# The last batch's output path of a four-batch cross-attention kernel, written as a program of its own

**Profiler page.** How to read it: one execution, slowest core, us unless ns; L and a number is a source line. 1 busy time by engine, 2 the same in 40 slices (tenths; PEclk the granted TensorE clock), 3 DMA queues, 4 the chain that set the end, 5 groups by cost and what they waited for, 6 DMA issues and landing times.

```text
span 351.8 us, 5962 instructions
## 1 busy us (share of the span) xinstructions
PE 282.2 (80%) x2053; PEld 202.6 (58%) x2053; DVE 217.2 (62%) x420; ACT 190.3 (54%) x350; POOL 93.0 (26%) x88
## 2 busy tenths in 40 slices
PE   3671869985988998998979899989879888586765
PEld 2450436842336675764856576658467656386654
DVE  4541785466666859876488688665758532627432
ACT  3441264288546587767365959655385862225330
POOL 2152000312100267640022774200237140015200
PEclk9995698788789999999999999999999999967898
DMA  6129993019127107401730190053200000000000
GB/s 188 16 62 182 126 318 107 2 45 132 59 68 122 38 17 112 109 2 46 89 122 0 45 153 26 0 103 61 89 2 1 2 0 2 30 0 2 0 2 30
DMA packets 21485, 22.06 MB, mean 63 GB/s; under 512 B 2388, under 2 KB 18600, under 8 KB 21464
## 3 DMA queue, kind: packets, MB, share of 16 engines
q1 hardware_dynamic: 20024, 18.37, 27.8%
q10 hardware_dynamic: 1440, 3.41, 2.7%
HBM read 11.02 MB, written 1.05 MB: 34 GB/s over the span
## 4 chain that ended last, share of the span: by engine, by line
PE 34%; issue 26%; ACT 11%; POOL 11%; DVE 11%; DMA 4%; SPq 1%; ACTq 0%; POOLq 0%; DVEq 0%
PE post_ps L463 10%; PE post_ps L467 4%; PE om L535 4%; DVE neg_max L1042 3%; PE pre_ps L450 3%; POOL y_l L1343 3%; PE s L508 3%; PE s L525 2%; POOL ft L1338 2%; ACT probs L810 2%; ACT q_stack L801 2%; DMA k_stack<-kp 2%; PE post_ps L586 2%; POOL ln L1283 1%; ACT y_h L824 1%
## 5 line engine op out<-in xcount | busy, mean ns | idle before, releaser
L1042 DVE TENSOR_REDUCE neg_max<-s 128x1 f32<-128x512 f32 x128 | 83.3, 684 | 26.2 <-PE s L508 25.5
L810 ACT ACTIVATE probs<-s 128x512 f32<-128x512 f32 x128 | 75.3, 598 | 29.4 <-PE s L525 28.6
L508 PE MATMUL s<-k_stack,q_stack 97*128 97x512 bf16 x128 | 49.5, 410 | 22.9 <-DMA k_stack<-kp 14.7
L525 PE MATMUL s<-q_stack,k_stack 109*128 109x256 bf16 x256 | 50.5, 281 | 2.9 <-ACT q_stack L801 2.1
L508 PEld LDWEIGHTS s<-k_stack,q_stack 97*128 97x128 bf16 x128 | 12.3, 98 | 49.4 <-DVE neg_max L1042 25.6
L535 PE MATMUL om<-probs,vals 128*17 128x256 f32 x512 | 35.4, 397 | 0.7 <-ACT probs L810 0.7
L525 PEld LDWEIGHTS s<-q_stack,k_stack 109*128 109x128 bf16 x256 | 20.9, 101 | 17.1 <-ACT probs L810 3.8
L1283 POOL TENSOR_TENSOR ln<-ln,minus_half 128x2 f32<-128x2 f32 x8 | 5.6, 704 | 94.3 <-DVE ln L1006 94.3
L1068 DVE TENSOR_TENSOR y_l<-post_ps,y_h 128x512 fp32r<-128x512 f32 x16 | 10.9, 690 | 31.2 <-ACT y_h L824 31.2
L801 ACT ACTIVATE q_stack<-om 13x1024 bf16<-13x1024 bf16 x16 | 16.3, 1017 | 13.7 <-PE om L515 13.4
L824 ACT ACTIVATE y_h<-post_ps 128x512 fp32r<-128x512 f32 x16 | 9.3, 596 | 26.0 <-PE post_ps L467 20.1
(11 more groups left out here) (226 smaller groups left out, 679.9 us busy)
## 6 DMA issues: line engine op xcount, KB each, us to landing
k_stack<-kp SPq DMA_DIRECT2D x48, 128.0 KB
q_stack<-qp SPq DMA_DIRECT2D x48, 64.0 KB
cx<-in_ctx_dram SPq DMA_DIRECT2D x5, 512.0 KB, 6.3
pcx<-in_ctx_dram ACTq DMA_DIRECT2D x3, 512.0 KB, 3.6
xz<-in_x_dram SPq DMA_DIRECT2D x5, 256.0 KB, 5.2
raw_late<-in_L_xattn_fc_w_dram SPq DMA_DIRECT2D x1, 1024.0 KB, 12.4
raw_late<-in_L_xattn_proj_w_dram SPq DMA_DIRECT2D x1, 1024.0 KB, 12.2
h<-in_x_dram ACTq DMA_DIRECT2D x3, 256.0 KB, 2.4
```

The lines of the kernel that those rows point to most:

```text
L508: pe.matmul(s1[:, s % 2, :], q_stack[0:ROW_MAX, hd, chunk(t)], k_stack[0:ROW_MAX, hd, :], start=True, stop=True).then_inc(s1_full, 1)
L525: mm = pe.matmul(s2[:, s % 2, i * LQ:(i + 1) * LQ], k_stack[:, hd, chunk(k)], q_stack[:, hd, :], start=True, stop=True)
L810: act.activation(probs[:, g % 2, s // 2, k:k + 2, :], s2[:, s % 2, :].rearrange("p (k n) -> p k n", k=2), ACT.Exp).then_inc(s2_free, 1)
L1042: dve.tensor_reduce(neg_max[:, g % 2, s % 2, s // 2:s // 2 + 1], s1[:, s % 2, :], AX.X, ALU.max, negate=True).then_inc(s1_free, 1)
```

**Starting point.**

| what | value |
|---|---|
| time, median of 3 runs | 351.56 us (351.48 to 352.56) |
| the profiled execution's own time | 353.57 us |
| its span | 351.8 us |
| its mean granted TensorE clock | 0.927 of full speed |
| TensorE busy | 282.2 us, 80% of the span |
| VectorE busy | 217.2 us, 62% |
| ScalarE busy | 190.3 us, 54% |
| GpSimd busy | 93.0 us, 26% |
| bytes read from and written to HBM | 11.02 MB, 1.05 MB |

**Reference program.**

```python
def layer0(x, ctx, mask):                 # cross-attention block
    q = layer_norm(x) @ q_w + q_b         # 4 x 256 x 256, in 16 heads
    k, v = ctx @ k_w + k_b, ctx @ v_w + v_b     # 4 x 512 x 256
    attn = softmax(where(mask, q k^T / 4, min))
    hidden = attn v @ cproj_w + cproj_b + x
    y = gelu_tanh(layer_norm(hidden) @ fc_w + fc_b)    # width 1024
    return hidden + y @ proj_w + proj_b

def layer1(h, ctx):                       # one head of width 256, no mask
    q, k, v = h @ w_q.T, ctx @ w_k.T, ctx @ w_v.T
    probs = softmax(q k^T / 16)
    return h + alpha * ((probs v) @ w_o.T)

out = layer1(layer0(x, ctx, mask), ctx)
```

**Change tried.** The output path of batch 3 is no longer run by `post` but by new functions `tail`, on a slot table of its own (`TAIL_AT`). It uses six banks: the attention's own score and output banks and `pre_ps`. Its intermediates lie in the memory of `wq`, `kf`/`kp`, `q_stack`/`k_stack`, `probs`, `zT`, `cx` and the mask. The head outputs are transposed and normalised group by group (O0 to O3), the projection runs in two halves (CPa, CPb). The two folded weights of layer 1 are applied to the context instead of to the queries and to the mixed context: `c2` = `wt` applied to the transposed context (C20, C21, with `wt` the transpose of `wa` by WTH and WTL) and `cw` = context times `wo` (CW0, CW1). G and PC go for this batch; DL then contracts over the 512 context rows with `cw`. The chain from HT to the store runs for each half of the rows separately, and each half is stored by its own DMA. The copy of the head outputs of the last group moves from slot 37 to slot 32 on ScalarE. The loop over batches 1 and 2 is unrolled. The second load of the last context is gone. The slots of batch 2's output path (`LATE_AT`) stay as they were.

The core of the diff (ahead of the four engines' parts: constants and buffers; then SyncE, TensorE, ScalarE, VectorE, GpSimd in this order; the ScalarE and VectorE forms of the single steps are the same copies, subtractions, reductions and additions as in `post`, on the tiles named here):

```diff
-LAST_ORDER = [W_OT, W_OT + 1, W_NT, W_CP, W_CT, W_CT + 1, W_ZT, W_F, W_F + 1, W_F + 2, W_F + 3, W_PJ,
-              W_HT, W_G, W_S, W_S + 1, W_PT, W_PT + 1, W_PC, W_DL]
-LAST_AT = {7: "OT", 8: "NT", 9: "CP", 10: "CT0", 11: "CT1", 12: "ZT", 14: "F0", 15: "F1", 16: "F2",
-           18: "F3", 19: "PJ0", 20: "PJ1", 21: "PJ2", 22: "PJ3", 23: "CX", 24: "HT", 25: "G", 26: "S0",
-           27: "S1", 29: "PT0", 30: "PT1", 31: "PC", 32: "DL"}
+TAIL_AT = {7: "WTH WTL", 8: "C20", 11: "C21", 16: "CW0", 20: "CW1", 24: "O0", 26: "O1", 28: "N0", 32: "O2",
+           33: "CPa O3", 35: "N1 CPb", 40: "ZT", 42: "F0 F1", 44: "F2", 46: "F3", 47: "PJ0", 51: "PJ1 PJ2",
+           53: "PJ3", 54: "HT0", 55: "HT1 S0 S1", 58: "PT0", 60: "PT1", 63: "DL0", 65: "DL1"}
+LAST_SLOT = 70
+
+
+TAIL_USES = (("WTH", 0), ("WTL", 0), ("C20", 0), ("C21", 0), ("CW0", 0), ("CW1", 0), ("O0", 1), ("O1", 2),
+             ("N0", 1), ("O2", 2), ("CP", 0), ("O3", 1), ("N1", 2), ("ZT", 3), ("F0", 4), ("F1", 1),
+             ("F2", 2), ("F3", 5), ("H0", 0), ("H1", 5), ("HT0", 3), ("HT1", 4), ("S0", 1), ("S1", 2), ("PT0", 3),
+             ("PT1", 4), ("DL0", 5), ("DL1", 0))
+TAIL_BANKS = 6
+TAIL_SPLITS = ("C20", "C21", "CW0", "CW1", "N0", "N1", "ZT", "HT0", "HT1", "PT0", "PT1")
...
+        with nc.sbuf_tensor("c2_h", [P, DC, LK], F32R) as c2_h, nc.sbuf_tensor("c2_l", [P, DC, LK], F32R) as c2_l:
+            c2 = c2_h, c2_l
...
+        with nc.sbuf_tensor("cw_h", [P, TK, D], F32R) as cw_h, nc.sbuf_tensor("cw_l", [P, TK, D], F32R) as cw_l:
+            cw = cw_h, cw_l
...
+        with nc.sbuf_tensor("q_stack", [ROWS, H, LQ], BF16) as q_stack, nc.sbuf_tensor("k_stack", [ROWS, H, LK], BF16) as k_stack:
+            pass
+        ft_z = sb("ft_z", [P, 4, 2 * LQ])
+        fx_z = sb("fx_z", [P, 4, 2 * LQ])
+        p1T_z = pair("p1T_z", [P, TK, LQ])
...
+        with nc.sbuf_tensor("probs", [P, 2, GH, TK, LQ], F32) as probs:
+            pass
+        y_z = pair("y_z", [P, FC, LQ])
+        sb("probs_rest", [P, 2 * FC, LQ])
...
+        wt = wv
+        aT_z = zT
+        z2_z = mask_f[:].rearrange("p (t d) -> p t d", t=TQ)
+        probs1_z = cx[:].rearrange("p (t k) d -> p t (k d)", t=TQ)
...
+        tail_banks = [pre_ps[:], s1[:, 0, :], s1[:, 1, :], s2[:, 0, :], s2[:, 1, :], om[:]]
...
-            with eng.Fori(1, B - 1) as b:
+            for b in range(1, B - 1):
...
             def epilogue():
-                sp.wait_ge(h_free, 16 * (B + 1))
+                for t in range(TQ):
+                    bank, count = tail_use(f"DL{t}")
+                    sp.wait_ge(tail_free[bank], count)
+                    sp.dma_start(out[B - 1].rearrange("(p t) d -> p t d", t=TQ)[:, t, :], xz[:, t, :]).then_inc(h_free, 16)
+                sp.wait_ge(h_free, 16 * (B + TQ))
...
+            def tail(step):
+                def open_(name):
+
+                    bank, count = tail_use(name)
+                    if count > 1:
+                        pe.wait_ge(tail_free[bank], count - 1)
+                    elif bank == 0:
+                        pe.wait_ge(pre_free, PRE_USES * B)
+                    elif bank < 3:
+                        pe.wait_ge(s1_free, NS * B)
+                    elif bank < 5:
+                        pe.wait_ge(s2_free, NS * B)
+                    else:
+                        pe.wait_ge(o_done, NG * B)
+                    return tail_banks[bank]
+
+                def ready(name):
...
+                if step in ("WTH", "WTL"):
+                    o = open_(step)
+                    src = wa["HL".index(step[2])]
+                    for c in range(DC):
+                        for k in range(DC):
+                            mm = pe.transpose(o[:, c * D + k * P:c * D + (k + 1) * P], src[:, k, chunk(c)].bitcast(F32), ident[:])
+                    fill(mm, step)
+                elif step in ("C20", "C21"):
+                    c = int(step[2])
+                    o = open_(step)
+                    ready("WTH")
+                    ready("WTL")
+                    fill(product(o, wt, lambda w, k: w[:, k, chunk(c)], cT, lambda v, k: v[:, k, :], DC), step)
+                elif step in ("CW0", "CW1"):
+                    o = open_(step)
+                    for i in range(2):
+                        t = 2 * int(step[2]) + i
+                        mm = product(o[:, i * D:(i + 1) * D], cT, lambda v, k: v[:, k, chunk(t)], wo, lambda w, k: w[:, k, :], DC)
+                    fill(mm, step)
+                elif step[0] == "O":
+                    g = int(step[1])
+                    o = open_(step)
+                    pe.wait_ge(o_done, NG * (B - 1) + g + 1)
+                    for t in range(TQ):
+                        mm = pe.transpose(o[:, chunk(t)], oT[:, g, chunk(t)], ident[:])
+                    fill(mm, step)
+                elif step in ("N0", "N1"):
+                    c = int(step[1])
+                    o = open_(step)
+                    for g in (2 * c, 2 * c + 1):
+                        ready(f"O{g}")
+                    for t in range(TQ):
+                        mm = pe.transpose(o[:, chunk(t)], z2_z[:, t, chunk(c)], ident[:])
+                    fill(mm, step)
+                elif step in ("CPa", "CPb"):
+                    k = "ab".index(step[2])
+                    o = open_("CP") if k == 0 else tail_banks[tail_use("CP")[0]]
+                    ready_high(f"N{k}")
+                    for t in range(TQ):
+                        for i in range(2):
+                            pe.matmul(o[:, t * D:(t + 1) * D], aT_z[0][:, k, chunk(t)], wc[i][:, k, :],
+                                      start=k == t == i == 0, stop=False)
+                    ready(f"N{k}")
+                    for t in range(TQ):
+                        mm = pe.matmul(o[:, t * D:(t + 1) * D], aT_z[1][:, k, chunk(t)], wc[0][:, k, :], start=False,
+                                       stop=k == t == 1)
+                    if k == 1:
+                        fill(mm, "CP")
+                elif step == "ZT":
+                    o = open_(step)
+                    pe.wait_ge(tail_z2, 1)
+                    for c in range(DC):
+                        for t in range(TQ):
+                            mm = pe.transpose(o[:, c * LQ + t * P:c * LQ + (t + 1) * P], z2_z[:, t, chunk(c)], ident[:])
+                    fill(mm, step)
+                elif step[0] == "F":
+                    i = int(step[1])
+                    o = open_(step)
+                    ready_high("ZT")
+                    fill(products([(o[:, j * LQ:(j + 1) * LQ], lambda w, k, f=2 * i + j: w[:, k, chunk(f)], lambda v, k: v[:, k, :])
+                                   for j in range(2)], wf, aT_z, DC, aT_z, lambda: ready("ZT")), step)
+                elif step[:2] == "PJ":
+                    i = int(step[2])
+                    o = [(open_(n) if i == 0 else tail_banks[tail_use(n)[0]])[:, 0:D] for n in ("H0", "H1")]
+                    pe.wait_ge(tail_y_hi, i + 1)
+                    for t in range(TQ):
+                        for k in range(2 * i, 2 * i + 2):
+                            for a in range(2):
+                                pe.matmul(o[t], y_z[0][:, k, chunk(t)], wp[a][:, k, :], start=k == a == 0, stop=False)
+                    pe.wait_ge(tail_y_lo, i + 1)
+                    for t in range(TQ):
+                        for k in range(2 * i, 2 * i + 2):
+                            mm = pe.matmul(o[t], y_z[1][:, k, chunk(t)], wp[0][:, k, :], start=False, stop=k == FC - 1)
+                        if i == 3:
+                            fill(mm, f"H{t}")
+                elif step[:2] == "HT":
+                    t = int(step[2])
+                    o = open_(step)
+                    ready(f"H{t}")
+                    for c in range(DC):
+                        mm = pe.transpose(o[:, chunk(c)], xz[:, t, chunk(c)], ident[:])
+                    fill(mm, step)
+                elif step[0] == "S":
+                    t = int(step[1])
+                    o = open_(step)
+                    ready_high(f"HT{t}")
+                    fill(products([(o, lambda v, k: v[:, k, chunk(t)], lambda v, k: v[:, k, :])], aT_z, c2, DC, aT_z,
+                                  lambda: ready(f"HT{t}")), step)
+                elif step[:2] == "PT":
+                    t = int(step[2])
+                    o = open_(step)
+                    ready(f"S{t}")
+                    for k in range(TK):
+                        mm = pe.transpose(o[:, chunk(k)], probs1_z[:, t, chunk(k)], ident[:])
+                    fill(mm, step)
+                elif step[:2] == "DL":
+                    t = int(step[2])
+                    o = open_(step)
+                    ready_high(f"PT{t}")
+                    fill(products([(o[:, 0:D], lambda v, k: v[:, k, chunk(t)], lambda v, k: v[:, k, :])], p1T_z, cw, TK, p1T_z,
+                                  lambda: ready(f"PT{t}")), step)
...
+            def tail_slot(at):
```

(135 more changed lines are left out.)

167 lines of the change are left out of this document (119 added, 48 removed).

**Forecast.** TensorE was taken to pace the last batch's attention (68.30 of 77 us busy), then one dependent chain to set the end. Chain savings of 19 us and growth of 7: 351.56 - 19 + 7 = 339.6 us, range 334 to 346.

**After the run.** New time over old: 0.9617, so faster.

The changed kernel takes 338.47 us (median of 4 runs, 338.05 to 339.98; a fifth execution took 336.68) against 351.6 us: a ratio of 0.9617, with a 95% interval of 0.9574 to 0.9659, or 13.1 us less. The span of the profiled execution is 337.1 us instead of 351.8, its mean granted TensorE clock 0.944 instead of 0.927. HBM reads fall from 11.02 to 10.50 MB, by the context that is loaded once less.

A forecast was written before the change was run, and what follows sets the result against it.

The forecast's parts named there:

- Earlier start: Behind the last probability products: batch 3's second norm is transposed after 8 us in place of 16.7, 9 us saved.
- GELU: In batch 3's feed-forward: the fourth GELU chunk, read only at 320.83, no longer waits for a buffer, about 2 us saved.
- Layer 1: From residual add to last add: without two products and with row halves overlapping, 10.5 us instead of 18.4, 8 saved.
- Growth of the attention: In the last batch's attention: 10.8 us of added TensorE work, partly filling 8.7 us of idle time, grows it 7 us.
- Counted as nothing: The unrolled loop and the dropped context load: taken to change the time by nothing.
- The way to the other side: Additions block the attention's in-order queues, growing it 14 us; tail saves only 12; about 353.5 us; chance of slower 0.04.

**Why the prediction came out right, and which steps of it were off.**

The main cause of the measured 13.1 us is that the last batch's output path no longer runs as one chain behind everything else, and that its last part is shorter. Between the last probability products and the second norm of batch 3 there were 16.7 us, and now there are 10.8; between the residual add and the last add there were 18.2, and now there are 10.0. Moving batch 3's steps behind batch 2's again, and changing nothing else, took the kernel from 338.47 to 350.25 us; undoing the folded context products lengthened the last stage from 10.0 to 17.9 us and the kernel to 340.58. A smaller part is the granted clock: with products that nobody reads put into TensorE's waits, the old kernel gets 1.9 us faster (349.81 us) with no other change. The prediction of 339.6 us was 1.1 too high. That it came so near is partly luck: two of its terms erred by 3.0 and 3.5 us in opposite directions, one left out the clock, and 1.3 us came from places that it counted as nothing.

**Earlier start, 9 us forecast, 6.0 measured.** The prediction took the second norm of batch 3 to follow 8 us after the last probability products in place of 16.7, with batch 2's remaining products filling waits "instead of standing ahead". That it starts sooner was right; this size was the step that failed: it is 10.8, and batch 2's products do stand ahead. In the changed kernel the transposes of the second norm follow in TensorE's in-order queue straight behind batch 2's last product, with no wait for the norm (start us, us, engine, line, operation, the idle time before and what ended it; the first line is GpSimd making the norm's factor):

```profile
302.30 0.70 POOL L1615 TENSOR_TENSOR ln<-ln,minus_half 128x2 f32<-128x2 f32 x1 [15.57 <-DVE ln L1248]
...
303.75 0.69 DVE L1310 TENSOR_TENSOR y_l<-post_ps,y_h 128x512 fp32r<-128x512 f32 x1 [1.53 <-ACT y_h L1000]
...
304.36 0.73 DVE L1254 TENSOR_SCALAR mask_f<-xz,ln 128x256 f32<-128x256 f32 x2
...
304.83 0.64 PE L505 MATMUL post_ps<-wo_h,y_l 128*128 128x256 f32 x4
...
305.31 0.60 PE L761 MATMUL s<-ident,mask_f 128*128 128x128 f32 x4
```

VectorE had the factor at 303.0 us but applied it only at 304.36, behind the subtraction for batch 2 at 303.75. That delay alone cost little, since the norm was still ready before TensorE was free. Batch 2's own chain is what grew: its last product ends 10.9 us after the last probability products (305.48 from 294.56) where it took 7.6 before (299.06 from 291.51), and its mixed context starts 5.5 us after them instead of 2.1, behind batch 3's transposes and half a projection. 1.2 us of this went at the start, where TensorE's next transposes waited for the last softmax of batch 2's layer 1. Its row maxima were ready at 292.4, but ScalarE does it behind the copy of the last head outputs, which this change moved ahead and which has to wait for the last probability products:

```profile
294.62 0.38 ACT L991 ACTIVATE oT<-om 128x256 f32<-128x256 f32 x1 [2.04 <-PE om L573]
294.90 0.68 ACT L1030 ACTIVATE pcx<-post_ps,stat 128x512 f32<-128x512 f32 x1
```

About 1 us more, in the stage behind, went on ScalarE: the transposes of the second norm end at 305.9, but the copy that empties them starts at 306.89, since ScalarE first waits for batch 2's last add and issues its store (306.50). These costs are read from the trace; no run took the queues' order apart.

With batch 3's steps moved behind batch 2's only from the third head group on, so that nothing is interleaved with batch 2's last steps, this stretch took 16.4 us; with all of them moved, the first two head groups too, 22.1. So the interleaving and the early head outputs carry some 5.6 us each, but the share of the head outputs includes about 2.2 us of clock: batch 2's mixed context takes 4.60 us instead of 3.12, and the second part of batch 3's projection 1.66 instead of 0.99. The old chain was shorter than 22.1 us (16.7): this clock and the 1.2 us of the late softmax, which the old order of ScalarE didn't have, are 3.4 of the 5.4 us between them. The split steps may carry the rest, which was not tried.

**GELU, 2 us forecast, 2.9 measured, and the reason given was not the one that the runs show.** The prediction gave the gain to a fourth buffer for the GELU chunks. The old kernel's ScalarE was indeed idle 0.8 us before the fourth chunk's eviction, until the buffer was free. But the old kernel, with its old buffers, does the whole stage, from the second norm to the residual add, in 19.8 us instead of 22.6 once TensorE is given those idle products and keeps its clock at 1.00; the changed kernel takes 19.7. So the granted clock alone is enough for the gain: it was 0.71 in this stage before, where TensorE came into it out of 2.1 us of waiting for the second norm behind a half-idle stretch, and is 0.91 after. The fourth chunk, which was to be read earlier, is read 12.6 us after the second norm's transposes in the old kernel, 10.3 with the idle products and the old buffers, and 11.0 in the changed kernel. And with the new buffers but batch 3's steps behind batch 2's, the clock is at 0.78 in this stage, and it takes 20.3 us. What the fourth buffer gives by itself was not tried. If it gives something, that is spent again, on the 1 us of the store above and on a wait that the change brings in. The accumulator of the second feed-forward product for the second row half shares a bank with the fourth chunk, and the fourth chunk is emptied behind the high copies of the first two, at 317.1; TensorE is idle until then although the first high copy is there at about 315.8:

```profile
315.13 1.23 ACT L1101 ACTIVATE y_z_h<-fx_z 128x512 fp32r<-128x512 f32 x2 [0.82 <-DVE fx_z L1572]
316.27 0.82 ACT L1087 ACTIVATE fx_z<-om,bf 128x256 f32<-128x256 f32 x2
317.19 0.36 PE L776 MATMUL pre_ps<-wp_h,y_z_h 128*128 128x256 f32 x1 [3.62 <-ACT fx_z L1087]
```

That is read from the trace and not tried.

**Layer 1, 8 us forecast, 8.1 measured.** Right in size and in its two causes, the folded weights and the overlapping row halves. Tying the halves together costs 1.7 us (11.7 instead of 10.0). Undoing the folding costs 7.9 us with the halves kept. Together that is 9.6 us, more than the 8.1 gained: the two are not independent, as the halves meet again at the two whole products that come back. The clock has a part here too: the mixed context, which the folding removes, took 4.61 us in the old kernel's last stage and 4.62 with the folding undone, where it takes 3.12 at the full clock. So about 1.5 of the 8.1 us, and of the 7.9, is what half the clock costs, and the split is rough. The prediction did not say how the 8 splits.

**Growth of the attention, 7 us forecast, 3.5 measured.** This term was mis-sized, for two reasons. TensorE's busy time in the stretch grew by 6.1 us (56.96 to 63.07), not by the 10.8 forecast. Without the folded products and the transposes of the weight it is 57.55, so these take 5.5 us and not 8.6, and what is left for batch 3's early steps is 0.6 us and not 2.2 (the half projection that was counted with them came behind this stretch). The products had been priced at 0.15 us per 256 columns, as an average over a group of eight; in a longer row they start 0.12 us apart. And the new work found room: idle time fell from 8.0 to 5.5 us. With the folded products left out, the kernel takes 334.53 us, 3.9 less than changed, so the growth is theirs.

**Counted as nothing:** the time from the last add to the end fell by 0.8 us, with each half of the rows stored when it is done, and the part ahead of the last attention by 0.5, with the loop unrolled. The last context's second load was in no chain. None of the three was tried alone.

**The way to the other side** (the attention grows by 14 us, the tail saves only 12) was far off, on both counts: it grew by 3.5 and saved 17.8.

**What to carry to other kernels.**

The end of a pipelined kernel is a chain of latencies, and work of the batch before can fill its waits: pull the last batch's steps in between, and move products that don't depend on the chain into the last busy stage, even where that stage has TensorE at 88% busy. Price such an overlap with every engine's in-order queue in it, TensorE's too, since a product, a copy, a store or a subtraction of the other batch will stand ahead of the new chain. Filling TensorE's waits can give a second gain, in the clock of the stage behind (2.8 us in the stage behind the second norm here), and that gain must not be put down to buffers or order.

**What the runs showed of the hardware.**

With not a line changed, executions of the kernel before differ by several microseconds together with their granted clock. Of 13 executions of the kernel before, two had a mean clock of 0.945 and took 348.1 and 348.4 us; the others had 0.917 to 0.930 and took 351.0 to 353.1. At half the clock products of 256 columns start 0.21 us apart, as here in the kernel before, behind its second norm:

```profile
310.41 0.41 PE L463 MATMUL post_ps<-aT_h,wf_l 128*128 128x256 f32 x1
310.62 0.41 PE L463 MATMUL post_ps<-aT_h,wf_h 128*128 128x256 f32 x1
```

and at the full clock 0.12 us apart, as here in the changed kernel:

```profile
300.05 0.28 PE L501 MATMUL post_ps<-y_h,pc_h 128*128 128x256 f32 x1
300.17 0.28 PE L501 MATMUL post_ps<-y_h,pc_l 128*128 128x256 f32 x1
```

The Trainium skill, page "TensorE: Matmul & The Clock Gate", section "Wait — 56ns, not 53.3ns?", has back-to-back products start the number of columns divided by 1.2 GHz apart at the lower level, and divided by 2.4 GHz plus some 2.5 ns at the higher. Worked out from that for 256 columns, as an estimate, these are 213 and 109 ns. The trace agrees at the lower level (0.21 us) and shows about a tenth more at the higher (0.12 us), for these float32r products with a weight load for each.

The start of the kernel varies too, and the granted clock with it. The execution of the kernel with only the later steps moved was granted 1.00 between 45 and 75 us, where the changed kernel was granted 0.83, and came to the last attention 5.8 us earlier, at 220.3 us instead of 226.0. These are the windows, of the changed kernel and then of that one:

```profile
45.00:75.00 30.00, 26.50 (x161) 19.15 (x159) 17.64 (x39) 14.39 (x27) 3.60 (x4) 0.83 0.36 120
```

```profile
45.00:75.00 30.00, 25.59 (x204) 17.26 (x202) 20.94 (x44) 19.32 (x35) 5.99 (x6) 1.00 0.42 135
```

The two programs are the same there. That the clock is the cause of the earlier arrival is not shown: no run held it in this part, and the faster execution had been granted less before 45 us (0.66 instead of 0.73 between 20 and 45 us).
